# Deformable sampling on one core: three whole value groups sampled by TensorE and five gathered, in place of two whole groups and a shared one

## The chip, the cores and the metric

The kernel runs on one core of one Trainium2 chip. The metric is the device time of one execution in microseconds; of several runs the median counts. The profile is of one execution, and its own time is given beside its span.

## What is computed

The reference is a network of four layers over 4 images of 64 × 64 tokens with 128 channels: each layer a mixing step (`conv`) and a feed-forward step (`ffn`). All of it is one program. The change lies in the mixing step of the last layer, a deformable convolution with G = 8 value groups of 32 channels and K = 9 points each, so 72 points a token:

```python
v = (x @ v_w + v_b).reshape(b_, h_, w_, G, C)
deform = (x @ qd_w + qd_b).reshape(b_, h_, w_, G, K, 2)
scale = (x @ qs_w).reshape(b_, h_, w_, G, K, 1) + dscale
deform = (deform + prior) * jax.nn.sigmoid(scale) * MAX_SCALE
weights = (x @ qw_w + qw_b).reshape(b_, h_, w_, G, K)
out = _dcn_sample(v, deform, weights)
out = out.reshape(b_, h_, w_, G * C)
return out @ out_w + out_b
```

`_dcn_sample` reads, for each token, group and point, the four pixels around a place that depends on the token, weighs them bilinearly (pixels outside the image count as zero), multiplies by the point's weight and sums the 9 points of a group. The feed-forward step behind it mixes 8 experts of width 128, of which each token uses the two with the largest gates.

## The kernel before

Eight stages run one after the other (line 3310). The last, `layer3` (line 2563), first normalises all tokens, then builds two tables of values: `window_table` (line 3198) keeps in SBUF the values of the groups that TensorE samples, and `pixel_quads` (line 3255) writes to DRAM, for each pixel and each of the other groups, a row of 512 bytes with the four pixels of a 2 × 2 square. `pixel_quads` has a ring of 4 buffers; VectorE adds the bias, and SP stores two pieces of 192 KB a tile (line 3305).

The sampling loop then goes over 128 tiles of 128 tokens, and the experts of `SampledExperts` are woven into it. A point is sampled in one of two ways.

*Gathered.* VectorE works out the place of each point (`places`, line 2845) and the row number of its quad. GpSimd issues one indirect DMA for each such point (line 2825), 48 a tile, in six groups; a group's buffer is free when its sum of the tile before is done. VectorE multiplies the four pixels by the corner weights (`weigh`, line 2937) and adds them up (`sum_up`, line 2944).

*By TensorE.* The first 24 points are sets in 8 triples: two whole groups of nine, and six points of the third group, whose other three points are gathered. For a set, four matmuls (line 2792) multiply a hat function over the image rows of all eight windows with the table; VectorE multiplies the result with the hat function over the columns (`wide`, line 2915) and adds up nine such products (`dense`, line 2921). For the shared group `extras` (lines 2924 to 2929) adds up the six products and joins them to the gathered part. A set goes to one of 4 PSUM banks and waits for the `wide` that frees the bank.

The hats over the rows come from ScalarE, one triple at a time into two buffers: four Abs (line 2756), which end the step `apart`, and one Relu (line 2759), the step `hat`. `hat(m)` waits for the sets of triple m − 2. Its input is a row number for each token and point, in all partitions. It gets there through DRAM: VectorE's `rows` (line 2870) works out `along_y`; SP writes it to `l3c_heights` with one 4-byte element for each token and point (`lay`, line 2723), and reads back three points at a time, broadcast to 128 partitions, 192 KB each (`spreading`, line 2735), into two buffers. `spreading(m)` waits for `apart` of m − 2.

Each engine has a program of its own, written out by hand as a list of (lag, part), where lag says how many tiles behind the part runs. Each list is unrolled for four tiles (`skewed_turns`, line 74). SP's list and the end of TensorE's are:

```python
[(0, query_rows)] + [(1, spreading(m)) for m in range(2, TRIPLES)] + [(0, lay), (0, spreading(0)), (0, spreading(1))]
...
(1, sets(6)), (1, sets(7)), (GATES_LAG, gates)
```

Of the experts, `gates` and `normed` (lines 3057, 3114, 3141) run once in four tiles, on tokens three tiles behind: VectorE's `normed` normalises 512 tokens, TensorE turns them and multiplies by the router, VectorE's `gates` forms softmax and the two largest (28 short instructions at the end of its list), and TensorE's `tilted` turns the result. TensorE has `gates` at the end of its list and `tilted` at the start of the next tile, ahead of `sets(0)`. ScalarE has its part of `gates` ahead of `hat(0)` of the next tile. `up`, `unit` and `down` are the experts' two products and the Gelu, two experts a tile, seven tiles behind.

Of the kernel before, what the change touches and what calls it, by code (L numbers as in the profile page):

```python
# [8 lines left out]
ALU = mybir.AluOpType  # L9
# [5 lines left out]
P = 128  # L15
# [3 lines left out]
G = 4  # L19
# [2543 lines left out]
def layer3(nc, s, t):  # L2563
# [11 lines left out]
    DENSE, TABLED, FAR = SETS // K, -(-SETS // K), POINTS - SETS  # L2575
    SPARSE, TRIPLES, SHARED = GROUPS_V - DENSE, SETS // 3, SETS % K
    gathered = [slice(max(0, g * K - SHARED), (g + 1) * K - SHARED) for g in range(SPARSE)]
# [3 lines left out]
    assert SETS == 3 * TRIPLES and TRIPLES == SPARSE + 2 and TABLED == DENSE + 1 and SLABS * P == WINDOWS * H and WINDOW == 8  # L2581
    quads = nc.dram_tensor("l3c_quads", (B * H * SPARSE * W, 4 * CV), F32).ap()
    tokens = nc.dram_tensor("l3c_tokens", (C, TOKENS), F32).ap()
    with ExitStack() as stack:
# [16 lines left out]
        table = m.sbuf("l3c_table", [P, B, TABLED, SLABS, WIDE])  # L2601
# [11 lines left out]
        with ExitStack() as tables:  # L2613
# [8 lines left out]
            with nc.Block() as block:  # L2622
                @block.gpsimd
                def _(q):
                    q.iota(own_id[:], [[0, 1]], base=0, channel_multiplier=1).then_inc(ids_set, 1)
                    q.iota(rows_id[:], [[P // W, IMAGE_TILES]], base=0, channel_multiplier=0).then_inc(ids_set, 1)
                    q.iota(entry_id[:, 0:K - SHARED], [[0, K - SHARED]], base=0, channel_multiplier=0).then_inc(ids_set, 1)
                    q.iota(entry_id[:, K - SHARED:FAR].rearrange("p (g k) -> p g k", k=K),
                           [[W, SPARSE - 1], [0, K]], base=W, channel_multiplier=0).then_inc(ids_set, 1)
# [4 lines left out]
                def _(v):  # L2634
                    c = Chain(v, step)
                    v.wait_ge(ids_set, 6)
# [16 lines left out]
        window_table(nc, s, "l3w", v_w[:, 0:TABLED * CV], v_b[:, 0:TABLED * CV], table, TABLED, CV)  # L2653
        pixel_quads(nc, s, "l3p", v_w[:, DENSE * CV:V], v_b[:, DENSE * CV:V], quads, SPARSE, tokens)

        with ExitStack() as sampling:
# [10 lines left out]
            in_turned = 3  # L2667
# [3 lines left out]
            extra = moe.cut(P, CV)  # L2671
# [36 lines left out]
            add = Steps(ms.sem("l3c_add"), ["biased", "added"])  # L2708

            with nc.Block() as block:  # L2710
                @block.sync
                def _(sp):
# [12 lines left out]
                    def spreading(m):  # L2725
                        def body(n, k):
# [8 lines left out]
                            sp.dma_start(spread[m % 2], rows).then_inc(spread_in[m % 2], 16)  # L2735
# [5 lines left out]
                def _(a):  # L2741
# [6 lines left out]
                    def hat(m):  # L2748
                        def body(n, k):
                            a.wait_ge(spread_in[m % 2], 16 * (TRIPLES // 2 * n + m // 2 + 1))  # L2750
# [4 lines left out]
                            for j in range(SLABS):  # L2755
                                last = a.activation(hats[:, m % 2, j, :], spread[m % 2], ACT.Abs, bias=slab_row[:, j:j + 1])  # L2756
                            act_hat.did(last, f"apart{m}")
                            act_hat.need(a, f"apart{m}", n)
                            act_hat.did(a.activation(hats[:, m % 2, :, :], hats[:, m % 2, :, :], ACT.Relu, bias=1.0, scale=-1.0), f"hat{m}")  # L2759
                        return body  # L2760

                    def turned(n, k):
# [4 lines left out]
                    skewed_turns(a, TILES, [(UNITS_LAG, tilted), (1, hat(1)), (UNITS_LAG, unit(0)), (1, hat(2)), (0, query), (1, hat(3)), (UNITS_LAG, unit(1)),  # L2767
                                            (1, hat(4)), (1, hat(5)), (2, turned), (1, hat(6)), (1, hat(7)), (GATES_LAG, gates), (0, hat(0))], unroll=G)

                @block.tensor  # L2770
                def _(p):
# [9 lines left out]
                    def sets(m):  # L2781
                        def body(n, k):
                            act_hat.need(p, f"hat{m}", n)
                            for i in range(3):
# [5 lines left out]
                                for j in range(SLABS):  # L2790
                                    values = table[:, bass.ds(n // IMAGE_TILES, 1), number // K, j, :].rearrange("p b w -> p (b w)")
                                    last = p.matmul(ps_set[number % BANKS][:, 0:WIDE], hats[:, m % 2, j, i * P:(i + 1) * P], values, start=(j == 0), stop=(j == SLABS - 1))  # L2792
# [3 lines left out]
                    def turned(n, k):  # L2796
                        mix.need(p, f"summed{SPARSE - 1}", n)
# [4 lines left out]
                    def out(n, k):  # L2802
                        act_out.need(p, "turned", n)
                        find.need(p, "weight", min(n + 2, TILES - 1) if isinstance(n, int) else n + 2)
                        for h in range(V // P):
# [5 lines left out]
                                            (1, sets(1)), (UNITS_LAG, down(0)), (1, sets(2)), (UNITS_LAG, up(1)), (1, sets(3)),  # L2811
# [566 lines left out]
```

## Time and profile before

| | us |
|---|---|
| median of 3 runs | 18815.44 |
| lowest and highest | 18810.73, 18820.16 |
| the profiled execution, own time | 18809.72 |
| its span | 18808.0 |
| TensorE busy in the span | 13712.1 (73%) |
| GpSimd busy in the span | 8666.8 (46%) |
| VectorE busy in the span | 11138.4 (59%) |
| ScalarE busy in the span | 6442.7 (34%) |

In the profile PE is TensorE's matmul, PEld its weight load, DVE VectorE, ACT ScalarE, POOL GpSimd and SP SyncE; L2792 is line 2792. A record of a matmul of 32-bit floats is one of two for each matmul in the program. A busy share is an average over a stretch; the idle time in brackets at the end of a row of a timeline names what the wait ended with, and "issue" there is time in which the engine waited for nothing that the profile shows. A row with "x24" stands for 24 instructions in a row, and its length runs from the first start to the last modelled end. The granted clock is a share of 2.4 GHz.

### The profile page before, as it was taken

The page shows a single profiled execution, that of the slowest core. Times are in us where ns is not written, and L with a number is a line of the kernel's source. Part 1 is how long each engine was busy: PE and PEld are TensorE (multiplying, and loading weights), DVE is VectorE, ACT ScalarE, POOL GpSimd, SP SyncE. Part 2 cuts the span into 40 slices and gives each one's busy share as a digit, 9 for nine tenths or more (in the row PEclk, how much of TensorE's full clock was granted, in tenths as well). Part 3 has the DMA queues.
Part 4 walks back from the last instruction along what each step waited for, and adds up shares of the span by engine and source line. Part 5 has one row for each costly group of instructions (what it writes and reads, how often), then busy time and mean ns, then how long its engine had stood idle before and what let it go on. Part 6 is the DMA issues. An engine that isn't in the chain of part 4 may idle for free. (4 is left out here: it accounts for less than half of the span.)

```text
span 18808.0 us, 250824 instructions
## 1 busy us (share of the span) xinstructions
PE 13712.1 (73%) x67438; PEld 10517.2 (56%) x67439; DVE 11138.4 (59%) x25053; ACT 6442.7 (34%) x10413; POOL 8666.8 (46%) x9155
## 2 busy tenths in 40 slices
PE   0176258034478878888859888888888888889987
PEld 0164123012145558888856566666666666666765
DVE  8932223352477753333331367877888877888876
ACT  0010112032233221111102325555555555555554
POOL 0000220502200027777740047777777777777776
PEclk9555579556799965555559899999999999999998
DMA  0041211111100011111100065555555555555554
GB/s 27 1 67 24 62 50 50 36 50 38 43 10 12 11 16 8 8 8 8 8 7 0 32 144 80 81 80 81 81 81 81 80 82 81 81 81 81 81 80 82
DMA packets 1383960, 946.94 MB, mean 50 GB/s; under 512 B 746581, under 2 KB 1260933, under 8 KB 1381763
## 3 DMA queue, kind: packets, MB, share of 16 engines
q0 software_dynamic: 291360, 475.56, 17.3%
q1 hardware_dynamic: 1091364, 454.62, 13.3%
q8 instruction: 361, 5.91, 0.2%
q10 hardware_dynamic: 576, 8.39, 0.1%
q14 instruction: 299, 2.45, 0.1%
HBM read 770.51 MB, written 167.85 MB: 50 GB/s over the span
## 5 line engine op out<-in xcount | busy, mean ns | idle before, releaser
L2792 PE MATMUL l3c_ps_set<-l3c_table,x_turned 128*128 (+1 forms) x24576 | 6244.7, 412 | 270.0 <-DVE x_turned L2915 133.2
L2792 PEld LDWEIGHTS l3c_ps_set<-l3c_table,x_turned 128*128 128x128 f32 x24576 | 4692.6, 193 | 1698.0 <-issue 262.2
L2825 POOL DMA_INDIRECT l3c_taps<-l3c_quads,l3c_entry_at x3456 | 3274.8, 948 | 1053.0 <-issue 1012.5
L2825 POOL DMA_INDIRECT x_turned<-l3c_quads,l3c_entry_at x2688 | 2542.8, 946 | 832.3 <-issue 791.2
L2301 POOL DMA_INDIRECT l2m_taken<-l2f_table,l2m_source x2192 | 2069.4, 944 | 707.5 <-issue 703.2
L2915 DVE TENSOR_TENSOR x_turned<-l3c_ps_set,x_turned 128x288 f32<-128x288 f32 x3072 | 1381.4, 454 | 744.5 <-PE l3c_ps_set L2792 643.6
L2759 ACT ACTIVATE x_turned<-x_turned 128x1536 f32<-128x1536 f32 x1024 | 1521.3, 1486 | 32.5
L2756 ACT ACTIVATE x_turned<-x_turned,l3c_slab_row 128x384 f32<-128x384 f32 x2048 | 1087.9, 605 | 613.7 <-DMA x_turned<-l3c_heights 549.6
L2756 ACT ACTIVATE x_turned<-l3c_spread,l3c_slab_row 128x384 f32<-128x384 f32 x2048 | 1090.7, 604 | 565.8 <-PE l3c_ps_set L2792 558.0
L2356 DVE TENSOR_TENSOR l2f_sums<-l2f_sums,l2m_ps_out 128x20 f32 x2184 | 381.5, 175 | 1038.7 <-DVE l2f_sums L2356 840.6
L2393 PE MATMUL l2m_ps_dst<-l2f_at_dst,l2m_hot_t 128*128 x4400 | 979.7, 361 | 2.1 <-ACT l2m_hot_t L2370 2.0
L2393 PEld LDWEIGHTS l2m_ps_dst<-l2f_at_dst,l2m_hot_t 128*128 128x128 f32 x4400 | 971.7, 333 | 2.7 <-issue 2.6
L2401 PEld LDWEIGHTS l2m_ps_out<-l2m_message,l2m_hot 128*128 128x128 f32 x4384 | 969.1, 333 | 0.0
L2401 PE MATMUL l2m_ps_out<-l2m_message,l2m_hot 128*128 128x20 f32 x4384 | 942.9, 372 | 0.0
L2383 PE MATMUL l2m_ps_turn<-ident,l2m_hot 128*128 128x128 f32 x2200 | 540.9, 427 | 459.3 <-DVE l2m_hot L2323 459.3
L2944 DVE TENSOR_REDUCE x_turned<-l3c_taps 128x32 f32<-128x1152 f32 x384 | 817.4, 2129 | 0.0
L2365 ACT ACTIVATE l2m_message<-l2m_shifted 128x32 f32<-128x32 f32 x274 | 63.0, 230 | 2131.4 <-DVE l2m_shifted L2337 2131.4
L2079 DVE TENSOR_TENSOR x_turned<-x_turned 128x2048 f32<-128x2048 f32 (+1 forms) x442 | 745.0, 1736 | 6.7 <-ACT x_turned L2101 1.1
L2921 DVE TENSOR_REDUCE x_turned<-x_turned 128x32 f32<-128x2592 f32 x256 | 730.7, 2854 | 8.8
L2937 DVE TENSOR_TENSOR l3c_taps<-l3c_taps,l3c_ps_corner 128x1152 f32<-128x1152 f32 x384 | 517.3, 1347 | 365.4 <-DMA l3c_taps<-l3c_quads,l3c_entry_at 363.8
L2383 PEld LDWEIGHTS l2m_ps_turn<-ident,l2m_hot 128*128 128x128 f32 x2200 | 431.6, 224 | 484.5 <-issue 261.6
L2944 DVE TENSOR_REDUCE x_turned<-x_turned 128x32 f32<-128x1152 f32 (+1 forms) x384 | 655.1, 1706 | 0.0
(647 smaller groups left out, 19449.9 us busy)
## 6 DMA issues: line engine op xcount, KB each, us to landing
x_turned<-l3c_heights SPq DMA_DIRECT2D x512, 192.0 KB
l3c_spread<-l3c_heights SPq DMA_DIRECT2D x512, 192.0 KB
l3c_taps<-l3c_quads,l3c_entry_at POOLq DMA_INDIRECT x3456
l3c_quads<-l3p_corners SPq DMA_DIRECT2D x256, 192.0 KB, 3.5
x_turned<-l3c_quads,l3c_entry_at POOLq DMA_INDIRECT x2688
l2m_taken<-l2f_table,l2m_source POOLq DMA_INDIRECT x2192, 2.6
s_mix<-in_L_conv_weights SPq DMA_DIRECT2D x64, 512.0 KB, 10.0
l_slots<-l0z_empty SPq DMA_DIRECT2D x1, 18432.0 KB, 66.5
```

The costliest lines, as they stand in the source:

```text
L2079: last = v.tensor_tensor(view(target)[:, half, :, :], low, high, pick)
L2301: q.indirect_dma_start(taken[:, k, j, :], None, table, bass.IndirectOffsetOnAxis(ap=source[:, k, j:j + 1], axis=0)).then_inc(gathered[k], 16)
L2383: last = p.transpose(ps_turn[j // HALF][:, (j % HALF) * P:(j % HALF + 1) * P], hot[:, k, j, :], s.ident[:])
L2393: last = p.matmul(ps_dst[k][:, 2 * heads * j:2 * heads * (j + 1)], hot_t[:, k, j, :], at_dst[:, bass.ds(b, 1), :].rearrange("p b r -> p (b ...
L2401: last = p.matmul(ps_out[k][:, j * ROW:(j + 1) * ROW], hot[:, k, j, :], message[:, k, j, :], start=True, stop=True)
L2756: last = a.activation(hats[:, m % 2, j, :], spread[m % 2], ACT.Abs, bias=slab_row[:, j:j + 1])
L2759: act_hat.did(a.activation(hats[:, m % 2, :, :], hats[:, m % 2, :, :], ACT.Relu, bias=1.0, scale=-1.0), f"hat{m}")
L2792: last = p.matmul(ps_set[number % BANKS][:, 0:WIDE], hats[:, m % 2, j, i * P:(i + 1) * P], values, start=(j == 0), stop=(j == SLABS - 1))
L2825: q.indirect_dma_start(taps[g][:, j - gathered[g].start, :], None, quads, bass.IndirectOffsetOnAxis(ap=entry_at[:, k, j:j + 1], axis=0)).t ...
L2915: mix.did(v.tensor_tensor(prods[:, number % K, :, :], values, across, ALU.mult), f"wide{number}")
L2921: mix.did(v.tensor_reduce(sampled[:, k % 2, g * CV:(g + 1) * CV], prods.rearrange("p n c x -> p c n x"), AX_XY, ALU.add), f"dense{g}")
L2944: mix.did(v.tensor_reduce(sampled[:, k % 2, (DENSE + g) * CV:(DENSE + g + 1) * CV], pixels.rearrange("p q c -> p c q"), AX, ALU.add), f"su ...
```

## The change

27 of the 72 points, nine triples, become TensorE's: three whole groups. Five whole groups, 45 points, are gathered. The shared group's step goes. The numbers of triples and sets are now odd, so the hat buffers and the PSUM banks alternate from tile to tile, and the lists of TensorE, ScalarE and VectorE are written anew. The table had three groups and still has three; the quads have five groups instead of six.

```diff
-    DENSE, TABLED, FAR = SETS // K, -(-SETS // K), POINTS - SETS
-    SPARSE, TRIPLES, SHARED = GROUPS_V - DENSE, SETS // 3, SETS % K
-    gathered = [slice(max(0, g * K - SHARED), (g + 1) * K - SHARED) for g in range(SPARSE)]
+    DENSE, FAR = SETS // K, POINTS - SETS
+    SPARSE, TRIPLES = GROUPS_V - DENSE, SETS // 3
+    gathered = [slice(g * K, (g + 1) * K) for g in range(SPARSE)]
...
+    assert SETS == 3 * TRIPLES and SETS == DENSE * K and SLABS * P == WINDOWS * H and WINDOW == 8
...
-        table = m.sbuf("l3c_table", [P, B, TABLED, SLABS, WIDE])
+        table = m.sbuf("l3c_table", [P, B, DENSE, SLABS, WIDE])
...
-        window_table(nc, s, "l3w", v_w[:, 0:TABLED * CV], v_b[:, 0:TABLED * CV], table, TABLED, CV)
+        window_table(nc, s, "l3w", v_w[:, 0:DENSE * CV], v_b[:, 0:DENSE * CV], table, DENSE, CV)
...
-in_turned = 3
+in_turned = 2
...
-extra = moe.cut(P, CV)
...
-                sp.dma_start(spread[m % 2], rows).then_inc(spread_in[m % 2], 16)
+                sp.dma_start(spread[(k + m) % 2], rows).then_inc(spread_in[(k + m) % 2], 16)
...
-                a.wait_ge(spread_in[m % 2], 16 * (TRIPLES // 2 * n + m // 2 + 1))
+                a.wait_ge(spread_in[(k + m) % 2], 16 * (TRIPLES * (n // 2) + (TRIPLES * (k % 2) + m) // 2 + 1))
...
-                    last = a.activation(hats[:, m % 2, j, :], spread[m % 2], ACT.Abs, bias=slab_row[:, j:j + 1])
+                    last = a.activation(hats[:, (k + m) % 2, j, :], spread[(k + m) % 2], ACT.Abs, bias=slab_row[:, j:j + 1])
...
-                act_hat.did(a.activation(hats[:, m % 2, :, :], hats[:, m % 2, :, :], ACT.Relu, bias=1.0, scale=-1.0), f"hat{m}")
+                act_hat.did(a.activation(hats[:, (k + m) % 2, :, :], hats[:, (k + m) % 2, :, :], ACT.Relu, bias=1.0, scale=-1.0), f"hat{m}")
...
-        skewed_turns(a, TILES, [(UNITS_LAG, tilted), (1, hat(1)), (UNITS_LAG, unit(0)), (1, hat(2)), (0, query), (1, hat(3)), (UNITS_LAG, unit(1)),
-                                (1, hat(4)), (1, hat(5)), (2, turned), (1, hat(6)), (1, hat(7)), (GATES_LAG, gates), (0, hat(0))], unroll=G)
+        skewed_turns(a, TILES, [(UNITS_LAG, tilted), (1, hat(1)), (UNITS_LAG, unit(0)), (1, hat(2)), (0, query), (1, hat(3)), (1, hat(4)), (UNITS_LAG, unit(1)),
+                                (1, hat(5)), (1, hat(6)), (2, turned), (1, hat(7)), (1, hat(8)), (GATES_LAG, gates), (0, hat(0))], unroll=G)
...
-                        last = p.matmul(ps_set[number % BANKS][:, 0:WIDE], hats[:, m % 2, j, i * P:(i + 1) * P], values, start=(j == 0), stop=(j == SLABS - 1))
+                        last = p.matmul(ps_set[(SETS * k + number) % BANKS][:, 0:WIDE], hats[:, (k + m) % 2, j, i * P:(i + 1) * P], values, start=(j == 0), stop=(j == SLABS - 1))
...
-            mix.need(p, f"summed{SPARSE - 1}", n)
+            mix.need(p, f"dense{DENSE - 1}", n)
...
         skewed_turns(p, TILES, [(UNITS_LAG, tilted), (1, sets(0)), (0, query), (UNITS_LAG, bias), (UNITS_LAG, up(0)),
-                                (1, sets(1)), (UNITS_LAG, down(0)), (1, sets(2)), (UNITS_LAG, up(1)), (1, sets(3)),
-                                (UNITS_LAG, down(1)), (1, sets(4)), (2, turned), (1, sets(5)), (2, out),
-                                (1, sets(6)), (1, sets(7)), (GATES_LAG, gates)], unroll=G)
+                                (1, sets(1)), (UNITS_LAG, down(0)), (1, sets(2)), (1, sets(3)), (UNITS_LAG, up(1)), (1, sets(4)),
+                                (UNITS_LAG, down(1)), (1, sets(5)), (2, turned), (1, sets(6)), (2, out),
+                                (1, sets(7)), (1, sets(8)), (GATES_LAG, gates)], unroll=G)
...
-                        mix.need(v, "extra", n - 1)
-                values = ps_set[number % BANKS][:, 0:WIDE].rearrange("p (c x) -> p c x", x=REACH)
+                        mix.need(v, f"dense{DENSE - 1}", n - 1)
+                values = ps_set[(SETS * k + number) % BANKS][:, 0:WIDE].rearrange("p (c x) -> p c x", x=REACH)
...
-
-        def extras(n, k):
-            mix.need(v, f"wide{SETS - 1}", n)
-            mix.did(v.tensor_reduce(extra, prods[:, 0:SHARED, :, :].rearrange("p n c x -> p c n x"), AX_XY, ALU.add), "extra")
-            mix.need(v, "extra", n)
-            own = sampled[:, k % 2, DENSE * CV:(DENSE + 1) * CV]
-            mix.did(v.tensor_tensor(own, own, extra, ALU.add), "joined")
...
         skewed_turns(v, TILES, [(1, corners), (1, wide(0)), (UNITS_LAG, bias), (1, wide(1)), (1, weigh(0)), (1, wide(2)), (1, wide(3)), (0, offsets),
-                                (1, wide(4)), (1, sum_up(0)), (1, wide(5)), (0, places), (1, wide(6)), (0, shares), (1, wide(7)), (UNITS_LAG, unit(0)),
-                                (1, wide(8)), (1, dense(0)), (1, wide(9)), (1, weigh(1)), (1, wide(10)), (1, sum_up(1)), (1, wide(11)), (0, rows),
-                                (1, wide(12)), (1, wide(13)), (0, crossed), (1, wide(14)), (1, weigh(2)), (1, wide(15)), (1, sum_up(2)), (1, wide(16)),
-                                (UNITS_LAG, unit(1)), (1, wide(17)), (1, dense(1)), (1, wide(18)), (1, weigh(3)), (1, wide(19)), (1, sum_up(3)), (GATES_LAG, normed),
-                                (1, wide(20)), (1, weigh(4)), (1, wide(21)), (1, sum_up(4)), (1, wide(22)), (2, added), (1, weigh(5)), (1, wide(23)),
-                                (1, extras), (1, sum_up(5)), (GATES_LAG, gates)], unroll=G)
+                                (1, wide(4)), (1, sum_up(0)), (1, wide(5)), (0, places), (1, wide(6)), (1, wide(7)), (0, shares), (1, wide(8)),
+                                (1, dense(0)), (1, wide(9)), (UNITS_LAG, unit(0)), (1, wide(10)), (1, weigh(1)), (1, wide(11)), (1, sum_up(1)), (1, wide(12)),
+                                (0, rows), (1, wide(13)), (1, wide(14)), (0, crossed), (1, wide(15)), (1, weigh(2)), (1, wide(16)), (1, sum_up(2)),
+                                (1, wide(17)), (1, dense(1)), (1, wide(18)), (1, wide(19)), (UNITS_LAG, unit(1)), (1, wide(20)), (1, weigh(3)), (1, wide(21)),
+                                (1, sum_up(3)), (1, wide(22)), (GATES_LAG, normed), (1, wide(23)), (1, weigh(4)), (1, wide(24)), (1, sum_up(4)), (1, wide(25)),
+                                (2, added), (1, wide(26)), (1, dense(2)), (GATES_LAG, gates)], unroll=G)
...
-WINDOW, WINDOW_POINTS = 8, 24
+WINDOW, WINDOW_POINTS = 8, 27
```

## Rows read from the trace of the kernel before

**Rows 1.** Busy time by stretch, of PE, PEld, DVE, ACT, POOL (xcount); clock, DMA share, GB/s

```profile
10774.00:11008.00 234.00, 193.28 (x1001) 160.93 (x1000) 128.71 (x252) 0.00 (x0) 0.00 (x0) 0.95 0.88 243
11397.00:18606.00 7209.00, 6415.12 (x27122) 4942.32 (x27121) 5770.65 (x11130) 4136.90 (x5730) 5454.01 (x5760) 0.95 0.54 81
```

**Rows 2.** GpSimd's timeline (start, us, what, idle before), and idle time of line 2825

```profile
14097.33 0.94 POOL L2825 DMA_INDIRECT x_turned<-l3c_quads,l3c_entry_at  x1 [0.30 <-issue]
...
  issue: 1803.7, 5920
```

**Rows 3.** TensorE's timeline, tile B and the start of C (start us, us, what)

```profile
14097.73 6.08 PE L2792 MATMUL l3c_ps_set<-l3c_table,x_turned 128*128 x24 [2.22 <-ACT x_turned L2759]
...
14104.99 5.98 PE L2792 MATMUL l3c_ps_set<-l3c_table,x_turned 128*128 x24
...
14125.09 5.99 PE L2792 MATMUL l3c_ps_set<-l3c_table,x_turned 128*128 x24
...
14137.40 11.81 PE L2792 MATMUL l3c_ps_set<-l3c_table,x_turned 128*128 x48
14149.88 6.08 PE L2792 MATMUL l3c_ps_set<-l3c_table,x_turned 128*128 x24 [0.67 <-DVE x_turned L2915]
```

**Rows 4.** TensorE's timeline, the starts of two A tiles and the end of D

```profile
14040.70 8.13 PE L2792 MATMUL l3c_ps_set<-l3c_table,x_turned 128*128 x24
...
14247.83 11.81 PE L2792 MATMUL l3c_ps_set<-l3c_table,x_turned 128*128 x48
...
14280.04 1.02 PE L3074 MATMUL l3e_ps_up<-ident,x_turned 128*8 128x128 f32 x4 [17.19 <-DVE x_turned L3172]
14280.85 7.53 PE L2792 MATMUL l3c_ps_set<-l3c_table,x_turned 128*128 x24
...
14290.84 5.98 PE L2792 MATMUL l3c_ps_set<-l3c_table,x_turned 128*128 x24
```

**Rows 5.** Busy time by stretch around D's end, columns as in rows 1

```profile
14259.64:14280.85 21.21, 2.52 (x16) 1.94 (x17) 16.27 (x40) 5.67 (x8) 16.04 (x17) 0.59 0.24 62
14280.85:14290.84 9.99, 9.99 (x37) 7.18 (x37) 1.19 (x3) 5.38 (x7) 7.56 (x8) 0.84 0.30 75
```

**Rows 6.** VectorE's timeline, the tail of D

```profile
14257.33 0.86 DVE L3128 BATCH_NORM_STATS2 x_turned<-x_resident 128x6 f32 x4
...
14260.31 0.45 DVE L2915 TENSOR_TENSOR x_turned<-l3c_ps_set,x_turned 128x288 f32<-128x288 f32 x1
...
14268.56 1.35 DVE L2937 TENSOR_TENSOR l3c_taps<-l3c_taps,l3c_ps_corner 128x1152 f32<-128x1152 f32 x1 [3.17 <-DMA l3c_taps<-l3c_quads,l3c_entry_at]
...
14270.32 1.95 DVE L2926 TENSOR_REDUCE x_turned<-x_turned 128x32 f32<-128x1728 f32 x1
...
14272.41 2.07 DVE L2944 TENSOR_REDUCE x_turned<-l3c_taps 128x32 f32<-128x1152 f32 x1
14274.40 0.18 DVE L3155 TENSOR_REDUCE x_turned<-l3e_ps_y 128x4 f32<-128x32 f32 x1
...
14279.79 0.19 DVE L3172 TENSOR_TENSOR x_turned<-x_turned 128x32 f32<-128x32 f32 x1
```

**Rows 7.** Costliest groups of the page: the reduction of a whole group

```profile
L2921 DVE TENSOR_REDUCE x_turned<-x_turned 128x32 f32<-128x2592 f32 x256 | 730.7, 2854 | 8.8
```

**Rows 8.** SP's issues and ScalarE's hat, tile B; SP's wait (us, times, longest)

```profile
14126.56 0.32 SPq L2735 DMA_DIRECT2D l3c_spread<-l3c_heights  x1
14127.11 0.37 SPq L2723 DMA_DIRECT2D l3c_heights<-x_turned  x1
14141.69 0.32 SPq L2735 DMA_DIRECT2D x_turned<-l3c_heights  x1
...
14124.40 2.13 ACT L2756 ACTIVATE x_turned<-l3c_spread,l3c_slab_row 128x384 f32<-128x384 f32 x4 [1.60 <-PE l3c_ps_set L2792]
...
SPq L100 <- DMA l3c_heights<-x_turned: 1216.8, 82, 16.5
```

**Rows 9.** Groups by line, VectorE in the stage pixel_quads

```profile
L3296 DVE TENSOR_TENSOR l3p_corners<-l3p_ps_v,l3c_v_b 128x384 f32<-128x384 f32 x256 | 130.8, 552 | 104.2 <-DMA l3c_quads<-l3p_corners 92.8 <-PE l3p_ps_v L3284 11.2
```

More of the change, by code:

```diff
@@ L2580, in layer3 @@
     WIDE = REACH * CV
-    assert SETS == 3 * TRIPLES and TRIPLES == SPARSE + 2 and TABLED == DENSE + 1 and SLABS * P == WINDOWS * H and WINDOW == 8
+    assert SETS == 3 * TRIPLES and SETS == DENSE * K and SLABS * P == WINDOWS * H and WINDOW == 8
     quads = nc.dram_tensor("l3c_quads", (B * H * SPARSE * W, 4 * CV), F32).ap()
@@ L2626, in _ @@
                     q.iota(rows_id[:], [[P // W, IMAGE_TILES]], base=0, channel_multiplier=0).then_inc(ids_set, 1)
-                    q.iota(entry_id[:, 0:K - SHARED], [[0, K - SHARED]], base=0, channel_multiplier=0).then_inc(ids_set, 1)
-                    q.iota(entry_id[:, K - SHARED:FAR].rearrange("p (g k) -> p g k", k=K),
-                           [[W, SPARSE - 1], [0, K]], base=W, channel_multiplier=0).then_inc(ids_set, 1)
+                    q.iota(entry_id[:].rearrange("p (g k) -> p g k", k=K), [[W, SPARSE], [0, K]], base=0, channel_multiplier=0).then_inc(ids_set, 1)
                     q.iota(reach_id[:], [[1, REACH]], base=0, channel_multiplier=0).then_inc(ids_set, 1)
@@ L2635, in _ @@
                     c = Chain(v, step)
-                    v.wait_ge(ids_set, 6)
+                    v.wait_ge(ids_set, 5)
                     c(v.tensor_copy(lane[:], own_id[:]))
```

6 rows, old and new, of the table mix are left out of this document.

## The prediction

> **What bounds the kernel now.** I read the busy time by stage first, then the timelines of single engines over one group of four tiles, because the sampling loop repeats with that period: ScalarE, TensorE and VectorE unroll four tiles, and the expert gating comes once in four. The stages say that 7209 of the 18808 us are one steady stretch of 30 such groups, 240.3 us each [rows 1]. No engine looks full there: TensorE is busy 6415 us (89%), VectorE 5771 (80%), GpSimd 5454 (76%), ScalarE 4137 (57%). GpSimd's timeline corrects this: a gather is 0.94 us of work behind 0.30 us of issue, 1.25 with the rounding; 5920 of all 6144 gaps are of that kind, 1803.7 us or 0.30 each [rows 2]. 48 gathers at 1.25 us are 60.0 us a tile and 240 us a group: the time of the group. GpSimd is the bound, and it never waits.
>
> What would bound next is read from TensorE. I call the four tiles of a group A, B, C and D. B begins at 14097.73 and C at 14149.88, with only 0.67 us of waiting in between, so a tile is 52.15 − 0.67 = 51.5 us of TensorE work, and its first three sets with what follows take 14104.99 − 14097.73 = 7.26 us [rows 3]. A triple alone (24 records) lasts 5.99 us and two in a row 11.81, so a further triple costs 5.82 [rows 3]. D ends with the gates: the last sets stop near 14259.6, and the next tile's sets begin only at 14280.85 [rows 4]. In those 21.2 us TensorE has 2.5 us of work, at a granted clock of 0.59 (0.5 is the lower of its two levels, 1.2 GHz), and waits for VectorE's gates; the next 10 us run at 0.84 [rows 5], and the opening of A takes 14290.84 − 14280.85 = 10.0 us instead of 7.26 [rows 3, 4].
>
> **The change, part by part.** *Gathers.* 48 become 45 a tile: 45 × 1.25 = 56.25 us, 225 us a group. GpSimd stops being the bound if anything else needs more than 225. VectorE's waits for gathered taps (3.17 us inside D's tail [rows 6]) go, and what is late next is TensorE.
>
> *Sets.* 24 become 27 a tile, one more triple: + 5.82 us, 57.3 us a tile, 229.2 a group. That alone is over 225. As a check from the other side: TensorE's 6415 us are 213.8 a group; with 4 × 5.82 they are 237.1 of busy time, before any wait.
>
> *D's end.* TensorE's program goes gates, then `tilted`, then the next tile's sets, so it stands until VectorE has finished `gates`. I work that out in three pieces. (1) The last wait for TensorE that holds VectorE back ahead of `normed` is that for set 21. The seventh triple began 14137.40 − 14097.73 = 39.67 us into B [rows 3]; one more triple ahead of it makes 45.5, and set 21 ends 1.94 later, at 47.4. (2) Then on VectorE: wide 21 (0.45), the sum of group 3 (2.07 [rows 6]), wide 22 (0.45; its set is ready at 49.4), `normed` (14260.31 − 14257.33 = 2.98 [rows 6]): 53.3. (3) The tail: from wide 20 to the end of `gates` it took 14279.99 − 14260.31 = 19.68, of which 3.17 was waiting. Four wides stand after `normed` as before. Out go the weighing of the sixth group (1.35), the shared group's reduction and join (14272.41 − 14270.32 = 2.09) and the sixth sum (14274.40 − 14272.41 = 1.99); in comes the whole third reduction, 2.85 [rows 6, 7] with its wait, 2.9. That is 19.68 − 3.17 − 1.35 − 2.09 − 1.99 + 2.9 = 14.0. So the gates end at 53.3 + 14.0 = 67.3, and with the 0.81 of `tilted` [rows 4] D lasts 68.1 us. TensorE's own end, 57.3 + 2 of gate work, is well below. Bounds: 66.5 if VectorE is a little ahead; 72.9 if `normed` begins 2.3 us before TensorE's last set ends, as it did here (14257.33 against 14259.6).
>
> *The first sets of a tile.* They need `hat(0)`, and that needs a chain through DRAM: `lay` writes the row numbers out, one float at a time, `spreading(0)` reads them back, ScalarE makes the hats. In B ScalarE's sixth hat began at 14124.40, when the fourth triple released it; the last spread was issued 2.16 us later, `lay` 0.55 after that, `spreading(0)` 14.58 after `lay`, and TensorE's next tile began 8.19 after that [rows 3, 8]. That already cost the 0.67. Afterwards two things change. SP issues `lay` behind every spread of the tile before, and the last of these now waits for `apart6`, which waits for the fifth triple's sets, where it was `apart5` and the fourth's. The fifth triple began 27.4 us into B, 0.7 after the fourth released ScalarE; `down(1)`, which lay between, now comes behind the fifth. So the fifth ends at 27.4 − 0.7 + 5.82 = 32.5, with 24.8 us of TensorE work left. And `lay` carries 27 × 128 floats instead of 24 × 128. The chain from 32.5 is 2.16 + 0.55 + `lay` + 8.19. The trace has `lay` at one size only. At 14.58, unchanged, the chain is 25.5 and the wait 0.7; scaled by 27/24 `lay` is 16.4 and the wait 2.5; scaled from the longest wait for it, 16.5 [rows 8], it is 18.6 and the wait 4.7. I take 2.5: the mean wait, 14.84 in 82 [rows 8], is near B's, and 12 KB in 14.6 us cannot be a price of bytes, so the count of floats is the nearer measure. The Trainium skill, "DMA: Bandwidth & Descriptors", Rules for kernel authors, says that a strided last dimension lowers to one descriptor per element; by that the wait of 2.5 holds, and by a flat price the 0.7; no run here shows which.
>
> *Covered.* One more triple's hats on ScalarE lie beside the triple ahead (5.82 us); ScalarE's 4137 us are 34.5 a tile, so its hats are at most 4.3 a triple [rows 1], and uncovered they would cost that. One more spread of 192 KB on SP's queue lies beside two triples. VectorE gets three wides (1.35) and a whole reduction (2.9) and loses at least the shared group's reduction and join (2.09): at most + 2.2 us on 48 a tile [rows 1, 6, 7], within 57.3. The table of three groups is the same before and after, so that stage stays. The alternating buffers are renamed, not slower.
>
> *The quads.* `pixel_quads` writes five groups instead of six. The stretch of 234 us had DMA busy 0.88 of the time [rows 1], and VectorE waited 92.8 us for stores against 11.2 for TensorE [rows 9]: the stores bound it, so a sixth, 39 us, goes (bounds 0 and 39).
>
> **Sum.** A = 57.3 + 2.7 (opening) + 2.5 = 62.5; B and C = 57.3 + 2.5 = 59.8 each; D = 68.1: 250.2 us a group against 240.15 (14280.85 − 14040.70 [rows 4]), + 10.05. Counting all 128 tiles as 32 groups: + 322; less 39: + 283. The sum stands against the profiled execution, 18809.7 us; the median of the runs is 18815.4, within what runs differ. 18815 + 283 = 19098 us.
>
> **Rivals.** *The chain through DRAM stays hidden* (`lay` does not grow and its queue is free). The group is 250.2 − 7.5 = 242.7, + 82 − 39 = + 43: 18858 us. For it: with `lay` unchanged I get only 0.7. Against: B's boundary waited 0.67 already, with a shorter chain behind its last spread. A clock that doesn't fall in the shorter gap would give back at most A's 2.7 × 32 = 86 us, and bring this case to no change.
>
> *VectorE arrives late in D.* D takes 72.9: + 4.8 × 32 = + 154, 19252 us. For it: the lag seen here. Against: part of that lag was waiting for taps, and two more sets now lie between `dense(1)` and `normed`.
>
> *GpSimd still sets the pace* (the other side). If TensorE can absorb a triple, the group becomes 225: − 485 − 39, 18291 us. It decides if TensorE's real need is below 56.25 a tile. For it: 11% of TensorE's time is idle. Against: the triples follow each other without a gap at 5.82 us, so a tile has no slack inside, and the idle time is D's, which the change does not remove. The Trainium skill, "Perfetto Trace Analysis", Identifying the Most-Contended Engine, speaks for this rival: matmul busy share does not measure headroom, LDWEIGHTS busy share does; that is 4942 of 7209, 69%, here [rows 1], and by it TensorE would have a third to spare.
>
> **How the numbers follow.** Forecast 0.66, hidden chain 0.18, late VectorE 0.08, GpSimd's pace 0.08. The range 18850 to 19270 takes in the bounds of `lay` and the first three cases, and leaves out the last one and the edges. 0.2% is 38 us, about what a measurement of this kernel can tell from no change. Slower: the forecast, late VectorE and 0.11 of the hidden chain, 0.85; same 0.06; faster 0.09.
>
> **What would show it.** Right: gathers with waits between tiles and no wait of VectorE for taps; groups of about 250 us; TensorE starting tiles B, C and D out of waits of 2 to 3 us for `hat(0)`; a gap before A of about 11 us where it was 21; `lay` near 16.4 us; quads some 195 us long. Wrong: gathers still 1.25 us apart throughout, tile starts without a wait, or VectorE's `normed` ending after TensorE's last set.

## The result, and the profile after

The changed kernel takes 19212.95 us (median of 4 runs, 19209.93 to 19232.61); beside it the kernel before took 18815.41 (4 runs). The ratio is 1.0213, with a 95% interval of 1.0201 to 1.0226: slower, by 397.5 us, where 283 were forecast. The profiled execution shown here spans 19211.2 us and took 19212.94.

**Where it went, by stage.** The costliest group of instructions of the page now reads (columns as in [rows 7]), and TensorE's sets, by line, run from and to:

```profile
L2789 PE MATMUL l3c_ps_set<-l3c_table,x_turned 128*128 (+1 forms) x27648 | 7021.9, 413 | 282.1 <-ACT x_turned L2756 247.0
```

```profile
L2789 PE MATMUL l3c_ps_set<-l3c_table,x_turned x27648: 402/406/849, 11021.5 to 19120.5; 128*128 x180, 128*128 128x288 f32 x19
```

Sampling lasts 8099.0 us. Before, the same row of that view gives 7661.8:

```profile
L2792 PE MATMUL l3c_ps_set<-l3c_table,x_turned x24576: 406/406/850, 11049.1 to 18710.9; 128*128 x181, 128*128 128x288 f32 x19
```

So sampling costs 437.2 us more, what lies ahead of it 27.6 less, what lies behind it 6.4 less: together the 403.2 between the two spans. Ahead of it, `pixel_quads` runs from 10775.5 to 10976.5, 201.0 us, where line 3296 before ran from 10771.3 to 11002.5, 231.2. VectorE's waits there (view by line; before: [rows 9]):

```profile
  DMA l3c_quads<-l3p_corners: 72.8, 96
  PE l3p_ps_v L3274: 17.0, 24
```

**Where it went, by group.** Busy time between the start of one A tile and that of the A tile 26 groups later, columns as in [rows 1]:

```profile
11633.56:18241.85 6608.29, 6182.99 (x26001) 4782.03 (x26001) 5086.47 (x9646) 3961.54 (x5486) 4420.71 (x4681) 0.97 0.55 77
```

6608.29 / 26 = 254.2 us a group. The same 26 groups before give 6247.69 / 26 = 240.3:

```profile
11637.52:17885.21 6247.69, 5560.14 (x23505) 4283.56 (x23505) 5001.23 (x9646) 3585.32 (x4966) 4726.76 (x4992) 0.95 0.54 81
```

After the change TensorE is busy 94% of the stretch; GpSimd 67%, and it waits (idle time of line 2822, us and times; before: [rows 2]):

```profile
  issue: 1652.6, 5423
  DVE x_turned L2912: 963.1, 250
```

**TensorE's timeline**: the start of D, its last triples and end, A, the start of B (before: [rows 3, 4]):

```profile
14106.37 7.77 PE L2789 MATMUL l3c_ps_set<-l3c_table,x_turned 128*128 x24 [2.14 <-ACT x_turned L2756]
...
14115.32 5.98 PE L2789 MATMUL l3c_ps_set<-l3c_table,x_turned 128*128 x24
...
14153.55 11.81 PE L2789 MATMUL l3c_ps_set<-l3c_table,x_turned 128*128 x48
...
14175.39 1.02 PE L3064 MATMUL l3e_ps_up<-ident,x_turned 128*8 128x128 f32 x4 [7.85 <-DVE x_turned L3162]
14176.20 7.19 PE L2789 MATMUL l3c_ps_set<-l3c_table,x_turned 128*128 x24
...
14237.15 1.23 PE L2789 MATMUL l3c_ps_set<-l3c_table,x_turned 128*128 x4 [1.26 <-ACT x_turned L2756]
14240.07 6.68 PE L2789 MATMUL l3c_ps_set<-l3c_table,x_turned 128*128 x20 [1.68 <-issue]
```

The reader should see three things. The gap before A is 14176.20 − 14165.19 = 11.0 us, as forecast. Each of the other tiles starts out of a wait for `hat(0)`, as forecast. But the first triple behind such a wait takes 7.77 us, where it took 6.08 in [rows 3], behind a wait as long. Why is in TensorE's stretches (us, PE busy, granted clock, DMA share, GB/s):

```profile
14103.90:14106.37 2.47, 0.33 (x3) 1.00 0.36 74
14106.37:14114.46 8.09, 8.09 (x26) 0.79 0.34 91
14114.46:14165.19 50.73, 50.73 (x219) 1.00 0.60 77
14165.19:14176.20 11.01, 2.47 (x18) 0.65 0.29 71
14176.20:14185.85 9.65, 9.65 (x37) 0.87 0.23 62
```

The clock stands at its upper level of 2.4 GHz while TensorE waits, and falls to 1.2 GHz for a part of what it does right behind the wait. Worked out from the first set of every tile (tiles 8 to 118), a table of all groups; a slow opening is a first triple of over 6.5 us:

```
                       A      B      C      D    group  wait ahead of B, C, D   slow openings of B, C, D
before               55.7   52.9   53.1   78.6   240.3  1.21  1.27  1.26        10 of 83
forecast             62.5   59.8   59.8   68.1   250.2  2.5   2.5   2.5         none
after                61.9   62.3   60.5   69.5   254.2  1.97  2.42  2.27        60 of 83
```

(A's time holds the wait ahead of B, B's that ahead of C, and so on.) The waits came as forecast, 2.2 us for 2.5; B, C and D are 2.5, 0.7 and 1.4 us too long. Their first triples take 8.63, 7.02 and 7.44 us on the mean. In B part of it is the 1.68 us "issue" of the timeline: B is the tile at which TensorE's loop starts over, and in 18 of 27 groups TensorE stops there behind the fourth record of the first triple, for 0.3 to 2.5 us, 1.1 us a group on the mean; such an opening can count as slow too. In C and D, which have no such stop, 38 of 56 openings are slow where 8 of 56 were.

**The chain through DRAM**, SP's issues ahead of D (before: [rows 8]):

```profile
14081.58 0.32 SPq L2732 DMA_DIRECT2D x_turned<-l3c_heights  x1
14082.05 0.37 SPq L2720 DMA_DIRECT2D l3c_heights<-x_turned  x1
14097.69 0.32 SPq L2732 DMA_DIRECT2D l3c_spread<-l3c_heights  x1
```

From the end of the fifth triple (14079.22) it is 2.36 to the last spread, 0.47 to `lay`, 15.64 to `spreading(0)` and 8.68 to TensorE: 27.15 us, where 2.16 + 0.55 + 16.4 + 8.19 = 27.3 were forecast. SP's waits for `lay` (before: 1216.8 in 82, 14.84 each):

```profile
SPq L100 <- DMA l3c_heights<-x_turned: 1416.3, 91, 17.8
```

That is 15.56 each, 5% up and not 12.5%.

### The profile page after: what moved, and what is told of

It is laid out like the page before. It is cut to its first block and busy times, and to the rows that moved or that the text cites. A ratio compares the mean times of both kernels' runs of the same rounds, so it can differ in the third digit from the quotient of the medians.

```text
span 19211.2 us, 258053 instructions
## 1 busy us (share of the span) xinstructions
PE 14459.8 (75%) x70510; PEld 11118.2 (58%) x70511; DVE 11229.5 (58%) x25053; ACT 6904.9 (36%) x11053; POOL 8294.4 (43%) x8770
## 5 line engine op out<-in xcount | busy, mean ns | idle before, releaser
L2789 PE MATMUL l3c_ps_set<-l3c_table,x_turned 128*128 (+1 forms) x27648 | 7021.9, 413 | 282.1 <-ACT x_turned L2756 247.0
L2789 PEld LDWEIGHTS l3c_ps_set<-l3c_table,x_turned 128*128 128x128 f32 x27648 | 5307.0, 194 | 1869.2 <-issue 366.2
L2822 POOL DMA_INDIRECT x_turned<-l3c_quads,l3c_entry_at x2304 | 2177.1, 945 | 1602.1 <-DVE x_turned L2912 961.8
L2912 DVE TENSOR_TENSOR x_turned<-l3c_ps_set,x_turned 128x288 f32<-128x288 f32 x3456 | 1557.6, 454 | 1455.8 <-PE l3c_ps_set L2789 1366.4
L2756 ACT ACTIVATE x_turned<-x_turned 128x1536 f32<-128x1536 f32 x1152 | 1709.1, 1484 | 36.6
L2753 ACT ACTIVATE x_turned<-l3c_spread,l3c_slab_row 128x384 f32<-128x384 f32 x2304 | 1224.7, 603 | 880.3 <-PE l3c_ps_set L2789 477.2
L2753 ACT ACTIVATE x_turned<-x_turned,l3c_slab_row 128x384 f32<-128x384 f32 x2304 | 1225.0, 603 | 754.4 <-PE l3c_ps_set L2789 456.9
L2918 DVE TENSOR_REDUCE x_turned<-x_turned 128x32 f32<-128x2592 f32 x384 | 1095.6, 2853 | 13.3
L2093 PE MATMUL edge_ps_turned<-ident,x_turned 128*128 128x128 f32 x416 | 77.2, 372 | 791.4 <-DVE x_turned L2079 791.4
L1013 POOL DMA_INDIRECT l0r_row<-l_results,l0r_at x256 | 257.5, 1006 | 835.9 <-DVE l0r_at L1031 762.3
```

The source lines that it names most:

```text
L2753: last = a.activation(hats[:, (k + m) % 2, j, :], spread[(k + m) % 2], ACT.Abs, bias=slab_row[:, j:j + 1])
L2756: act_hat.did(a.activation(hats[:, (k + m) % 2, :, :], hats[:, (k + m) % 2, :, :], ACT.Relu, bias=1.0, scale=-1.0), f"hat{m}")
L2789: last = p.matmul(ps_set[(SETS * k + number) % BANKS][:, 0:WIDE], hats[:, (k + m) % 2, j, i * P:(i + 1) * P], values, start=(j == 0), stop ...
L2822: q.indirect_dma_start(taps[g][:, j - gathered[g].start, :], None, quads, bass.IndirectOffsetOnAxis(ap=entry_at[:, k, j:j + 1], axis=0)).t ...
L2912: mix.did(v.tensor_tensor(prods[:, number % K, :, :], values, across, ALU.mult), f"wide{number}")
L2918: mix.did(v.tensor_reduce(sampled[:, k % 2, g * CV:(g + 1) * CV], prods.rearrange("p n c x -> p c n x"), AX_XY, ALU.add), f"dense{g}")
```

## The experiments

All times are medians; the kernel before, beside them, took 18808 us with the first four, 18813 with the next four, 18833 with the last three. Of each edit the lines that it turns on are shown, and "..." stands for what is left out.

**1. `lay` ahead of the last spread.**

```diff
-... [(1, spreading(m)) for m in range(2, TRIPLES)] + [(0, lay), ...
+... [(1, spreading(m)) for m in range(2, TRIPLES - 1)] + [(0, lay), (1, spreading(TRIPLES - 1)), ...
```

> The changed kernel with one edit: SP issues `lay` ahead of the last spread of the tile before (`spreading(8)`) instead of behind it, so `lay` waits for `along_y` alone and starts some 4 us earlier. The changed kernel takes 19213 us; its groups take 254.1 us, in which TensorE waits 6.7 us at the starts of B, C and D and then loses 4.0 us more in the first triples of these tiles while the granted clock is low. Theory 1, the short wait is what brings the clock down: wait and clock loss go together, 10.7 to 11.5 us a group, 18845 to 18870 us, and first triples of 6.08 us. Theory 2, the wait is all that the chain costs and the slower triples have another cause: 6.7 us a group, 19000 us, first triples stay at 7.4 to 8.6 us. Theory 3, the chain is not what TensorE waits for (VectorE's tail or the DMA rings are): 19150 us or more.

Measured: 19042.2 us. All three waits are gone, and C is 57.2 us, TensorE's work alone. But the group is 248.7, not 243: no theory gave that. SP's issues, and what ScalarE and TensorE then did, in B:

```profile
14188.56 0.37 SPq L2720 DMA_DIRECT2D l3c_heights<-x_turned  x1
14192.53 0.32 SPq L2732 DMA_DIRECT2D l3c_spread<-l3c_heights  x1
```

```profile
14209.22 2.13 ACT L2753 ACTIVATE x_turned<-l3c_spread,l3c_slab_row 128x384 f32<-128x384 f32 x4 [8.00 <-DMA l3c_spread<-l3c_heights]
```

```profile
14212.99 14.63 PE L2789 MATMUL l3c_ps_set<-l3c_table,x_turned 128*128 x48 [3.64 <-ACT x_turned L2756]
```

The last spread, issued 4 us behind `lay`, is there only after 16.7 us. That is the longest of the 104 tiles from tile 12 on: in the 99 of them in which ScalarE waits for it, it comes after 13.4 us on the mean, 10.8 at the least. In the changed kernel the first spread of a tile, issued once `lay` has landed, comes after 4.2 (73 tiles in which ScalarE waits for it). So a wait has moved from the tile's start into its last two triples, where the clock falls too (14.63 us at a granted clock of 0.81 for what takes 11.81). Between 12000 and 18000 us TensorE waits 68.7 us for hats, in 47 places, 2.9 us a group. B's "issue" stop, here in 26 of 27 groups, takes 1.5 a group.

**2. The wait filled with work.**

```diff
+def filler(n, k):
+    if k != 2:
+        for i in range(4):
+            p.matmul(moe.ps_up[:, 0:QUERY], q_w[:, 0:P], q_w[:], start=True, stop=True)
...
-... (1, sets(8)), (GATES_LAG, gates)]
+... (1, sets(8)), (0, filler), (GATES_LAG, gates)]
```

> The changed kernel with work added and no wait removed: four more matmuls on constant data, whose result nobody reads, stand between the last sets of a tile and the first sets of B, C and D, about 2 us in which TensorE otherwise waits for `hat(0)`. Theory 1 (the clock falls because TensorE stood still): the chain through DRAM still sets the start of the tile, but the first triples come back to about 6.1 us; about 4 us a group less, 19085 us, up to 40 more where the added work ends after `hat(0)` is ready. Theory 2 (slow first triples have another cause): 19213 to 19255 us.

Measured: 19038.5 us, 174 less with more work done.

```profile
14038.82 2.10 PE L2809 MATMUL l3e_ps_up<-l3c_q_w 128*128 128x288 f32 x8
14040.88 6.08 PE L2789 MATMUL l3c_ps_set<-l3c_table,x_turned 128*128 x24
```

No first triple of B, C or D is slow in the whole stretch; D is 68.09 us and B and C 59.0, of which 2.0 is filling; the group is 248.5. So the slow triples come from TensorE's standing still. The gain exceeds the 128 us expected. Of the 5.7 us a group, the first triples give back 5.1: they take 6.0 us in place of 8.63, 7.02 and 7.44, and B's "issue" stop (1.1) is gone with them. The other 0.6 is that some 6.0 us of filling stand where 6.7 of waiting stood: SP's mean wait for `lay` is 14.8 here and not 15.6, and the filling covers the wait fully.

**3. The kernel before with three gathers left out.**

```diff
-for j in range(gathered[g].start, gathered[g].stop):
+for j in range(gathered[g].start, gathered[g].stop - int(g > 2)):
```

> The kernel before, with 45 gathers a tile instead of 48: the last of the nine points of the fourth, fifth and sixth gathered group is not fetched (its values are zeros, set once), everything else runs as before, all 24 sets and all of VectorE's work. If GpSimd set the pace (240.4 us a group), the group falls until the next bound: 225 us by GpSimd alone (18320 us), but D's end with the gates should hold it at 233 to 235 us, 18600 to 18640 us. If GpSimd did not set the pace: 18815 us.

Measured: 18512.5 us, ratio 0.9839 (0.9823 to 0.9855), some 90 us under the lower end of what I expected. GpSimd was the bound. The group is 231.7 us where 233 to 235 were expected: A, B and C are as they were, and D is 69.3 for 78.6.

**4. The first edit in the kernel before.** 

> The kernel before, with `lay` issued ahead of the last spread of the tile before, as in the first experiment. If GpSimd set the pace there, TensorE's waits for `hat(0)` (1.2 us at three tile starts of a group) were slack and removing them gives nothing: 18815 us, within 38. If TensorE's own chain set the pace: 3.7 us a group less, 18695 us.

Measured: 19025.1 us, ratio 1.0118: slower, which neither theory gave. `along_y` comes later there than the place that I gave `lay`: SP waits 541.7 us in 97 for it, with a spread queued behind, and this spread then stands behind `lay` as in the first experiment: it comes 16.4 us after its issue on the mean, and TensorE waits 395.6 us for hats between 12000 and 18000 us. SP's waits:

```profile
SPq L2723 <- DVE x_turned L2880: 541.7, 97, 5.9
```

As a test of GpSimd's pace the run says nothing; the eleventh does that.

**5. A smaller `lay`.** Rows of 12 of the 27 points only.

```diff
-heights[k % 2].rearrange("n p -> p n"), along_y[:, k % 2, :]
+heights[k % 2, 0:some, :].rearrange("n p -> p n"), along_y[:, k % 2, 0:some]
```

> The changed kernel, but from the third tile on `lay` writes the rows of only 12 of the 27 points; the other 15 keep those of the first two tiles, so the output isn't the reference's. Nothing else changes: `lay` stands where it stood, behind the last spread. SP's mean wait for `lay` was 14.84 us with 24 points and is 15.56 with 27. If both are a fixed part and a price per point, that is 0.24 us a point and 9.1 fixed, and 12 points take 12.0 us; if `lay` is proportional to its floats, as the prediction took it, 6.9; if its size does not matter, 15.6. In the first two cases the waits at the starts of B, C and D and the low clock behind them go: groups of 243 to 244 us in place of 254.1, 18860 to 18890 us. In the last one: 19213.

Measured: 18887.6 us; group 244.0, with D at 68.1 and C at 57.0.

```profile
SPq L100 <- DMA l3c_heights<-x_turned: 1019.8, 97, 11.4
```

10.5 us for 12 points and 15.56 for 27 are 0.34 a point on 6.5 fixed, between the split and the proportional price expected, and not flat. With the spreads in order and `lay` short, the waits and the low clock go together. What stays above the 242.4 of the ninth experiment is B's "issue" stop, here in 26 of 27 groups, 1.5 us a group.

**6. `lay` on ScalarE's queue.**

```diff
-sp.dma_start(heights[k % 2].rearrange("n p -> p n"), along_y[:, k % 2, :])
+a.dma_start(heights[k % 2].rearrange("n p -> p n"), along_y[:, k % 2, :])
...
-... (1, hat(5)), (1, hat(6)), ...
+... (1, hat(5)), (0, lay), (1, hat(6)), ...
```

> The changed kernel with `lay` issued by ScalarE, on ScalarE's own DMA queue, between `hat(5)` and `hat(6)`, some 3 to 4 us earlier than SP issued it and with no spread behind it on its queue. In the first experiment the last spread stood behind `lay` on SP's queue and landed only 16.7 us later in the trace; if that is what kept a third of the gain back, it comes now: no wait of ScalarE for the last spread, all three tile starts without a wait and without a low clock, groups of 243 to 244 us, 18860 to 18890 us. If the last spread was late for another reason (the rings are shared whoever issues): as there, 19040 us.

Measured: 19048.0 us, the time of the first experiment. ScalarE still waits for the last spread (us, times, longest):

```profile
ACT x_turned L2753 <- DMA l3c_spread<-l3c_heights: 248.2, 45, 7.5
```

The queue is not the point: where ScalarE waits for the last spread (97 of the same 104 tiles), it comes 13.5 us after its issue on the mean, for the 13.4 of the first experiment. The Trainium skill, "DMA: Bandwidth & Descriptors", Issuing engines are not separate DMA queues, says that transfers run on the same 16 DMA engines whoever starts them; this run agrees.

**7. The gating behind A's second triple.**

```diff
-[(UNITS_LAG, tilted), (1, sets(0)), (0, query), (UNITS_LAG, bias), (UNITS_LAG, up(0)), (1, sets(1)), ...
+[(1, sets(0)), (0, query), (1, sets(1)), (UNITS_LAG, tilted), (UNITS_LAG, bias), (UNITS_LAG, up(0)), ...
```

> The changed kernel with `tilted` (TensorE's turn of the expert gates, which waits for VectorE's gates) and `bias` behind the second triple of tile A instead of ahead of the first one, ScalarE's `tilted` behind `hat(2)`, its `hat(0)` ahead of the two later gate steps, and VectorE's `bias` behind `wide(3)`. `lay` is as in the changed kernel. The gap of 11.0 us between D's last sets and A's first, with 2.5 us of work in it, then holds A's first four sets as well: about 9.5 us a group less, 18910 us. A now starts out of a wait for `hat(0)` like the other tiles (the gap hid it), and with the clock loss behind it 1 to 2 us of this may go again: up to 18970. If VectorE, which still has the whole gating at this place, sets the pace: 19100 or more.

Measured: 18889.7 us, where 18910 were expected. D falls from 69.5 to 60.5; the waits for `hat(0)` stay, at 1.4 to 1.8 us, with 12 of 56 openings of C and D slow.

**8. Both of the last two.**

> The changed kernel with both: `lay` on ScalarE's queue and the gating behind A's second triple. If TensorE is the bound and these two are all that it loses: 254.1 - 10.7 - 9.5 = 234 us a group, 18565 us, 1.3% under the kernel before; four tiles of sets and gate work alone are 4 x 57.1 + 2.5 = 231 us a group. If VectorE becomes the bound (48 us of work a tile and the gating), 18700 to 18900.

Measured: 18988.6 us: 99 more than the seventh alone, and 424 more than the first sum expected. That sum took both losses as gone. But between 12000 and 18000 us ScalarE waits 591 us in 96 for spreads, and TensorE 201.5 in 96 for hats, inside the tiles: an early `lay` of single elements is not free.

**9. Whole rows to DRAM.** TensorE turns `along_y`, ScalarE copies it, and `lay` writes 27 rows of 512 bytes. It stands ahead of the last spread, as in the first experiment, so the two differ in how the rows are written.

```diff
+pe_rows.did(p.transpose(ps_back[0:SETS, 0:P], along_y[:, k % 2, :], s.ident[:]), "rows")
...
+act_rows.did(a.activation(along_t[:, k % 2, :], ps_back[0:SETS, 0:P], ACT.Copy), "rows")
...
-sp.dma_start(heights[k % 2].rearrange("n p -> p n"), along_y[:, k % 2, :])
+sp.dma_start(heights[k % 2], along_t[:, k % 2, :])
```

> The changed kernel with another way to DRAM: TensorE turns `along_y` (one transpose behind the fifth triple), ScalarE copies it out of PSUM ahead of `hat(6)`, and `lay`, which now waits for that copy, stands ahead of the last spread and writes 27 rows of 512 bytes instead of 3456 floats. If the floats one at a time are what makes `lay` long and what holds the spread behind it back, `lay` takes about as long as a spread (some 4 us), nothing is held back, and the three waits go as in the run with 12 points: groups of 243 to 244 us, 18860 to 18890 us. If any write to DRAM that is read back takes that long, the time is that of the first experiment, 19040 us.

Measured: 18838.2 us (ratio to the kernel before 1.0003, 0.9993 to 1.0012). Groups of 242.4: A 59.9, B 57.2, C 57.1, D 68.2, no opening of B, C or D slow, no "issue" stop. SP hardly waits for `lay` any more (first row below; the second is that of the first experiment, with the same order):

```profile
SPq L100 <- DMA l3c_heights<-l3c_along_t: 3.0, 5, 0.8
```

```profile
SPq L100 <- DMA l3c_heights<-x_turned: 997.9, 92, 12.8
```

The page counts the packets of the queue that carries SP's transfers (the second row is that of the changed kernel):

```profile
q1 hardware_dynamic: 702756, 471.60, 9.9%
```

```profile
q1 hardware_dynamic: 1142564, 471.60, 14.7%
```

439808 packets fewer for the same bytes; 128 tiles × (3456 − 27) are 438912. The Trainium skill, "DMA: Bandwidth & Descriptors", Rules for kernel authors, which the prediction weighed, says one descriptor per element of a strided last dimension: the trace agrees.

**10. That, and the gating behind A's second triple.**

> The changed kernel with that and with the gating behind A's second triple, as in the run that moved the gating alone. That run gained 323 us by itself, the run with 12 points 325. If the two losses are separate and TensorE is the bound: 254.1 - 10.1 - 9.5 = 234.5 us a group, 18560 us, 1.3% under the kernel before; the floor by TensorE's work is 4 x 57.1 + 2.5 = 231 us a group, 18460 us. If VectorE becomes the bound, 18700 to 18900, as where `lay` on ScalarE's queue and the later gating together gave 18989.

Measured: 18594.8 us, ratio to the kernel before 0.9874 (0.9857 to 0.9890): faster than both kernels. 26 groups, columns as in [rows 1]:

```profile
11587.72:17685.13 6097.41, 6045.23 (x26106) 4709.33 (x26106) 5075.41 (x9647) 3983.12 (x5591) 4464.83 (x4698) 1.00 0.32 83
```

234.5 us a group, TensorE busy 99% at a clock of 1.00.

**11. The same two edits in the kernel before.**

> The kernel before, 24 sets and 48 gathers, with the same two edits. If GpSimd's 48 gathers set the pace there, taking away TensorE's waits for `hat(0)` and the gap for the gating gives nothing: 18815 us, within 38. If TensorE's losses counted there too, as they do in the changed kernel: 4 x 51.5 + 2.5 = 208.5 us a group at best, and 18300 us or less.

Measured: 18834.4 us, ratio 1.0001 (0.9991 to 1.0011). 26 groups take 6258.67 us, 240.7 each, and the gathers stand 1.25 us apart: 5935 of the 6144 gaps are of 0.30 us "issue". The DMA share of these groups is 0.31, for 0.54 before, and the gathers come no faster, so it is not the transfers that set their pace:

```profile
14096.17 0.94 POOL L2836 DMA_INDIRECT l3c_taps<-l3c_quads,l3c_entry_at  x1 [0.30 <-issue]
14097.42 0.94 POOL L2836 DMA_INDIRECT l3c_taps<-l3c_quads,l3c_entry_at  x1 [0.30 <-issue]
```

## Why the prediction was right on the side and short on the size

*GpSimd bounds the kernel before:* right. The third experiment shows it by taking gathers away, the eleventh by two edits on TensorE's side that bring nothing. VectorE's waits for taps, 363.8 us before, are gone from the changed kernel, as forecast.

*A triple costs 5.82 us and the sets then bound:* right. The tile's work is 57.04 us (fifth experiment, C) for 57.3. The rival by which GpSimd keeps the pace is out: GpSimd waits 963 us. The Trainium skill's rule from "Perfetto Trace Analysis", Identifying the Most-Contended Engine, which spoke for it, takes MFU (the share of the peak FLOP/s) and LDWEIGHTS' busy share for the measures of headroom. LDWEIGHTS' share is 4709.33 of 6097.41 us, 77%, in the tenth experiment, where TensorE's matmuls are busy 99% of the time. So here the measurement decides: a share of 77% left this sequence of matmuls no room, and the 69% of [rows 1] did not mean a third.

*D's end at 68.1:* right, 68.1 to 68.2 in experiments 2, 5 and 9; the 69.5 of the changed kernel hold D's slow first triples (7.44 us on the mean for 6.08). VectorE did not come late; the 72.9 of that rival is out. *A's opening of + 2.7 us:* right; A alone is 59.9 in experiment 9, 57.1 + 2.8.

*`lay` at 16.4 and a wait of 2.5 us at B, C and D:* the wait was 2.2, the chain 27.15 for 27.3. Inside it `lay` grew by 5% and not 27/24, because by experiment 5 some 6.5 us of it are fixed; the way back through spread and hats is 0.5 longer, and this made up for it, which is luck. That the 0.67 us ahead of C came from this chain holds, although [rows 3] puts it down to VectorE: ScalarE's hat ends at 14149.61, 0.27 us ahead of C's start, and in the changed kernel at 14106.08, 0.29 ahead of D's.

```profile
14148.12 1.49 ACT L2759 ACTIVATE x_turned<-x_turned 128x1536 f32<-128x1536 f32 x1
```

*The step that failed is "B and C = 57.3 + 2.5", and D alike:* it counted the time that TensorE stands, and not what standing does to the triple behind it. I had priced that for A and its gap only. For B, C and D the sum puts it at nothing and gives no reason; it goes by the 6.08 of [rows 3], behind a wait of 2.22 us. That row was a draw that could have gone the other way: of the five waits of 2.1 to 2.4 us ahead of B, C and D in the kernel before, three were followed by a slow opening, and of the twelve such waits ahead of C and D in the changed kernel, ten. With waits of 1.2 us on the mean 10 of 83 openings were slow, with 2.2 us 60 are. Against 6.08 the first triples of B, C and D take 4.85 us a group more, B's stop (1.1) included, which the sum did not have either; the waits are 0.85 less than forecast. So the group is 254.2 and not 250.2, and all of sampling costs 437 us more where 322 were forecast. The filling of experiment 2 shows the cause, since it leaves the chain as it is and no opening is slow. Why B's stop goes there too stays open.

*Quads:* − 30 and not − 39 us: the wait for stores fell from 92.8 to 72.8, but VectorE waits 17.0 instead of 11.2 for TensorE, and the stage does not shrink in proportion.

*The rival of a hidden chain* (242.7 us a group) did not come true, but experiment 9 made it true: 242.4 a group, and 18838 us where it said 18858.

## What to carry to other kernels

Work moved off a full engine is paid for by the next one's losses as well as by its busy time (here 237.8 us a group of busy TensorE in 254.2): price the waits of that engine, and with each wait of TensorE the slower clock that may follow it. A row that shows no loss behind one wait is one draw; count how many waits of that length lost nothing. And where a small transfer writes element by element, look at what is queued with it before moving it forward: here starting it earlier only moved the wait, shortening it removed the wait, and the same edits that were worth nothing to the kernel bound by gathers gave 618 us to the one bound by TensorE.

## What the runs showed of the hardware that I had not expected

- A wait of some 2 us costs TensorE about 1.7 us more in the triple behind it, when the granted clock drops to 1.2 GHz: 7.77 us for 6.08, at a mean clock of 0.79.
- 3456 writes of 4 bytes delay other transfers: a spread of 192 KB issued 4 us behind them came after 13.4 us on the mean, from the same queue, and after 13.5 from another one (experiments 1 and 6); one issued after they had landed came after 4.2 (the changed kernel). With whole rows the DMA share of the 26 groups falls from 0.55 to 0.32 at 83 GB/s for 77 (experiment 10).
- The stop of TensorE for "issue" behind the fourth record of the first triple of a loop's lap, 0.3 to 2.5 us, comes in 18 of 27 groups of the changed kernel, in 26 in experiments 1, 5, 6, 8 and 11, in 23 in experiment 7, and in none in the kernel before and in experiments 2, 3, 4, 9 and 10. What decides it stays open: no run changes it alone.
